# Big weights in 28 transfers of 256 KB; recurrence and spike products of slots 16 to 28 over 32 columns, and one unread product of 192 columns

## The edit

- `STAGE` goes from 1024 to 512 columns: 28 transfers of 256 KB instead of 14 of 512 KB. Each of the seven staging buffers holds two of them. They are sent at steps 0, 1, 3, 5, 7, ... (7j/4) instead of 0, 3, 6, ...; the last one at step 47 instead of 39.
- The router weights and the next part of x are sent before the third and the fifth transfer (steps 3 and 7; before: 3 and 6).
- The gates of the first chunk go out between the transfers, ahead of the first whose step is 41 or later; the rest of the small weights and of x follow after the last transfer.
- In slots 16 to 28 the products of the recurrence take 8 steps, that is 32 columns, and so do the spike products once 8 steps are there (24 columns at first). The additional columns are not read.
- In those slots, but for the ones with `s % 8 == 0` (18 and 26), one product of 192 columns of a weight with itself goes to the third hidden bank; nobody reads it.

```diff
-STAGE, PIECE = 1024, 256
+STAGE, PIECE = 512, 256
 STAGES, PIECES = BIG_COLS // STAGE, BIG_COLS // PIECE
-STAGE_BUFS = 7
+STAGE_ROWS, STAGE_BUFS = 7, 14
 PIECES_FROM = 7
-STAGE_AT = [3 * j for j in range(STAGES)]
-ROUTER_BEFORE, X_NEXT_BEFORE, REST_AT = 1, 2, 62
+STAGE_AT = [7 * j // 4 for j in range(STAGES)]
+GATES_BEFORE = next(j for j, at in enumerate(STAGE_AT) if at >= 41)
+ROUTER_BEFORE, X_NEXT_BEFORE, REST_AT = 2, 4, 62
+
+KEPT_BUSY, BUSY_STEPS, BUSY_COLS = range(16, 29), 8, 192
...
 def steps_at(g):
 
-    return WARM_STEPS if g >= MOE_FROM[0] else 1
+    return WARM_STEPS if g >= MOE_FROM[0] else BUSY_STEPS if g in KEPT_BUSY else 1
...
-        rows = [sb(f"rows{j}", [P, TOKENS]) for j in range(STAGE_BUFS)]
-        stage = [r[:, 0:STAGE] for r in rows]
+        rows = [sb(f"rows{j}", [P, TOKENS]) for j in range(STAGE_ROWS)]
+        stage = [r[:, i * STAGE:(i + 1) * STAGE] for r in rows for i in range(STAGE_BUFS // STAGE_ROWS)]
...
-        ps_y = view(y_bank, P)
+        ps_y, ps_unread = view(y_bank, P), hid_bank[-1][:, 0:BUSY_COLS]
...
             for j in range(STAGES):
+                if j == GATES_BEFORE:
+                    gates_out(0)
                 wait(sp, h_hi_done, STAGE_AT[j])
...
+            def keep_busy():
+
+                products(ps_unread, [(wx_split[0][:, 0, 0:P], wx_split[0][:, 1, 0:BUSY_COLS])])
...
                     spike_step(s)
+                if g in KEPT_BUSY and s % SPIKE_STEPS:
+                    keep_busy()
```

More of the change, by code:

```diff
@@ L568, in _, with gates_out @@
             sp.dma_start(stream[:, :, PAD:PAD + RNN_TOK], x_t[:, :, 0:RNN_TOK]).then_inc(x_loaded, 16)
+            def gates_out(c):
+                sp.wait_ge(gate_ops, GATE_OPS * (c + 1))
+                n = CHUNK_TOKENS[c]
+                sp.dma_start(gates_dram[c % 2, 0:n], gates[c % 2][0:n]).then_inc(gates_stored, 16)
+                sp.wait_ge(gates_stored, 16 * (c + 1))
+                wait(sp, gated, N_ROUTED * (c - 1))
+                sp.dma_start(gates_all[c % 2][:, 0:n], gates_dram[c % 2, 0:n].rearrange("(o n) e -> o n e", o=1).broadcast_to((P, n, N_ROUTED))).then_inc(gates_loaded[c % 2], 16)
             for j in range(STAGES):
+                if j == GATES_BEFORE:
+                    gates_out(0)
                 wait(sp, h_hi_done, STAGE_AT[j])
@@ L578, in _ @@
                 sp.dma_start(stage[j % STAGE_BUFS], big_w[:, j * STAGE:(j + 1) * STAGE]).then_inc(stage_loaded[j % STAGE_BUFS], 16)
[L579 to L593, removed]
+            sp.wait_ge(gates_loaded[0], 16)
+            sp.dma_start(small[:, REST_FROM:], small_w[:, REST_FROM:]).then_inc(small_loaded, 16)
+            for j, (first, end) in enumerate(X_REST_PARTS):
+                sp.wait_ge(x_rest_loaded[j - 1] if j else small_loaded, 16)
+                sp.dma_start(stream[:, :, PAD + first:PAD + end], x_t[:, :, first:end]).then_inc(x_rest_loaded[j], 16)
+            for c in range(1, CHUNKS):
+                gates_out(c)
             for first, end in STORED:
```

## The program it belongs to

```python
x = x + L0(x)   # h = tanh(x_t @ Wx.T + h @ Wh.T), 256 steps in a row
x = x + L1(x)   # spiking layer, 256 steps in a row:
                #   u = a * (u - st) + (1 - a) * (x_t @ W + st @ Vz);  st = u > 1
x = x + L2(x)   # mixture of experts: 2 shared (silu(x w1) * (x w3)) w2, 8 routed gelu(x w1) w2,
                #   of which two are chosen for each token and weighted by gates
x = x + L3(x)   # 32 taps along time, projections, one scan over time, projection out
```

## Where the time went without the edit

| quantity | value |
|---|---|
| time, median of 3 runs | 370.52 us (367.87 to 371.14) |
| the profiled execution: its time, and the span of the slowest core in it | 368.82 us, 367.0 us |
| spans of the 8 cores | 362.5 to 367.0 us |
| PE busy | 338.6 us (92%) |
| DVE busy | 288.2 us (79%) |
| ACT busy | 257.1 us (70%) |
| GpSimd busy | 207.5 us (57%) |
| chain that ended last | PE 68%, DVE 12%, issue 6%, ACT 6%, GpSimd 4% |
| transfers of big weights | 14 of 512.0 KB, 4.6 us to landing |

### Profiler output for the unedited kernel

How to read it: one execution, slowest core, us unless ns; L and a number is a source line. 1 busy time by engine, 2 the same in 40 slices (tenths; PEclk the granted TensorE clock), 3 DMA queues, 4 the chain that set the end, 5 groups by cost and what they waited for, 6 DMA issues and landing times.

```text
span 367.0 us, 22374 instructions; the slowest of 8 cores (362.5 to 367.0 us)
## 1 busy us (share of the span) xinstructions
PE 338.6 (92%) x8902; PEld 326.3 (89%) x8902; DVE 288.2 (79%) x1667; ACT 257.1 (70%) x1227; POOL 207.5 (57%) x401
## 2 busy tenths in 40 slices
PE   2688898999899999999999999999999998998983
PEld 2587888999899999999999999999999997988873
DVE  3787699677456799876567798988878989989875
ACT  3455688666667678775666787887878777777714
POOL 2735357511551167437743487579545765898662
PEclk9999999999999999999999999999999999999997
DMA  7776443102000100010001000010001000100003
GB/s 177 230 204 188 122 143 90 32 4 62 4 4 4 62 4 4 5 48 21 4 4 59 6 3 4 6 63 5 2 4 63 5 4 5 60 31 4 3 0 117
DMA packets 7560, 17.07 MB, mean 47 GB/s; under 512 B 1824, under 2 KB 4000, under 8 KB 7456
## 3 DMA queue, kind: packets, MB, share of 16 engines
q1 hardware_dynamic: 7376, 15.64, 14.3%
q10 hardware_dynamic: 80, 0.00, 0.0%
HBM read 14.55 MB, written 1.08 MB: 43 GB/s over the span
## 4 chain that ended last, share of the span: by engine, by line
PE 68%; DVE 12%; issue 6%; ACT 6%; POOL 4%; DMA 1%; POOLq 0%; ACTq 0%; SPq 0%; DVEq 0%
PE rnn_bank L608 22%; PE hid_bank L608 19%; PE spike_bank L608 15%; PE y_bank L608 13%; DVE dve_bank L1053 2%; DVE hid_lo L1173 2%; POOL hid L1294 2%; DMA small<-small_w 1%; DVE w_split L1144 1%; ACT h_split L852 1%; POOL tap_sum L1305 1%; DVE h_split L1076 1%; DVE u_mem L1095 1%; DVE dve_bank L1095 1%; ACT hid L886 1%
## 5 line engine op out<-in xcount | busy, mean ns | idle before, releaser
L608 PE MATMUL rnn_bank<-h_split,wh_split 128*128 128x40 f16 (+1 forms) x3060 | 125.5, 179 | 10.3 <-ACT h_split L852 3.7
L608 PEld LDWEIGHTS rnn_bank<-h_split,wh_split 128*128 128x128 f16 x3060 | 107.0, 97 | 17.0 <-DVE h_split L1076 5.8
L608 PE MATMUL hid_bank<-stream_split,w_split 128*128 128x128 f16 (+1 forms) x1596 | 112.0, 214 | 0.3 <-issue 0.3
L608 PE MATMUL spike_bank<-spikes,v_split 128*128 128x40 f16 (+1 forms) x2040 | 91.0, 179 | 0.9 <-DVE spikes L1100 0.8
L608 PE MATMUL y_bank<-hid_hi,w_split 128*128 128x128 f16 (+1 forms) x864 | 89.6, 213 | 1.6 <-DVE stream L1182 1.2
L852 ACT ACTIVATE h_split<-rnn_bank 128x8 f16<-128x8 f32 x255 | 45.1, 177 | 64.7 <-PE rnn_bank L608 62.1
L608 PEld LDWEIGHTS hid_bank<-stream_split,w_split 128*128 128x128 f16 x1596 | 86.0, 98 | 0.6 <-issue 0.5
L1294 POOL TENSOR_TENSOR hid<-hid,gates_all 128x256 f32<-128x256 f32 (+1 forms) x72 | 58.7, 818 | 41.0 <-ACT hid L886 24.0
L1305 POOL TENSOR_TENSOR tap_sum<-tap_sum,tap_product 128x128 f32<-128x128 f32 (+3 forms) x114 | 64.9, 581 | 22.4 <-ACT tap_product L909 22.2
L608 PE MATMUL y_bank<-hid_lo,w_split 128*128 128x128 f16 (+1 forms) x432 | 73.9, 213 | 0.0
L1053 DVE SCALAR_TENSOR_TENSOR dve_bank<-stream,small,dve_bank 128x128 f32<-128x128 f32 (+3 forms) x212 | 73.2, 385 | 0.0
(11 more groups left out here) (157 smaller groups left out, 480.4 us busy)
## 6 DMA issues: line engine op xcount, KB each, us to landing
rows<-big_w SPq DMA_DIRECT2D x14, 512.0 KB, 4.6
gates_all<-gates_scratch SPq DMA_DIRECT2D x7, 512.0 KB, 3.9
small<-small_w SPq DMA_DIRECT2D x1, 772.0 KB, 7.7
stream<-x_t SPq DMA_DIRECT2D x2, 256.0 KB, 4.0
gates_all<-gates_scratch SPq DMA_DIRECT2D x2, 256.0 KB, 3.1
out_t<-stream SPq DMA_DIRECT2D x2, 256.0 KB, 2.8
small<-small_w SPq DMA_DIRECT2D x1, 384.0 KB, 3.9
stream<-x_t SPq DMA_DIRECT2D x1, 384.0 KB, 4.0
```

The source lines that it names most:

```text
L608: last = nc.tensor.matmul(out, w, v, start=first and j == 0, stop=j == len(pairs) - 1, skip_group_check=True)
```

## A guess before measuring

Up to slot 28 the recurrence's latency was taken to bound the kernel, later TensorE, busy 264.5 of 270 us. Terms of +0.2, -0.6, -2.1 and -0.2 us sum to -2.7 us: 367.8 us, range 364.2 to 371.0 us.

## Measured

Slower: a run takes 1.0% more time than it did.

The changed kernel takes 373.26 us (median of 8 runs, 372.08 to 375.82), the kernel before 369.99 us (8 runs, 367.87 to 371.14). The ratio is 1.0104 with a 95% interval of 1.0075 to 1.0133. The profiled execution of the changed kernel took 374.38 us. Four later runs of 381 to 385 us, in which cores of one die showed a lower granted clock (one of the wide products alone, three of the kernel before beside it), are left out of all that follows.

The account below looks back on a forecast made before the run.

Parts of the forecast that it names:

- The clock rises at about 28 us instead of 41.: From slot 16 on: wide and unread products make TensorE busier, bringing the rise from about 41 us to about 28.
- After the rise the twelve products of a recurrence step take 0.46 us instead of 0.55; seven slots save 0.6 us.: Seven slots left before 29, after the rise: the recurrence's twelve products save 0.09 us per slot, -0.6 us.
- The added work costs 0.2 us in the slots before the rise.: Six slots at the lower level: twelve 40-column products take 0.59 us against 0.55; 0.03 us per slot, +0.2 us.
- Slots 29 to 33 save 2.1 us.: Slots 29 to 33: some 54 products of 64 columns save 25 ns each, 100 narrower ones 11 ns; -2.1 us counted.
- The smaller transfers are worth 0.2 us, since no engine waits long for big weights.: Transfers of big weights: smaller ones land sooner, but waits show only 0.4 us spent on them; -0.2 us.
- The other side of the forecast: If the clock doesn't rise earlier, the unread product delays each recurrence step by 0.1 us: 371.8 us.

## Afterwards

### Why the prediction was wrong

The forecast was 367.8 us, 2.7 us under the 370.52 us then known for the kernel before; the kernel came out 1.0% slower than it, at 373.26 us.

**The main cause** is the new place of the gates in the transfer queue. The changed kernel sends the first chunk's gates between the transfers of big weights. Its sync engine waits for their store, and then the broadcast of the gates and the last four transfers, 1.25 MB, leave within 2.0 to 4.2 us by core and overlap; in the kernel before the broadcast left on every core after the last of the big weights had landed, and alone. Meanwhile a packet of instructions comes late: those of q8 start 5.4 to 9.6 us apart instead of at most 4.8 us. TensorE stands idle at slot 49 for 1.0 to 5.4 us, on every core, and goes on 1.0 to 1.5 us after the late packet has ended (in the kernel before no idle time from slot 44 to 54 is over 0.6 us). With that order of the gates alone put into the kernel before, with its large transfers and without the added products, the stop is there on every core, the mean span of the cores went from 366.5 to 368.6 us and the time by 0.5%; with the new transfers and this order, but without the added products, it went to 368.4 us and the time by 0.7%; with the same small transfers spread evenly and the gates after them it stayed at 366.5 us. So about 2 us of the changed kernel's 2.5 us of mean span (369.0 us, measured in another sitting) are these transfers on top of one another. The rest, about 0.5 us, is what the wide and the unread products cost alone (367.0 us), and that is within the uncertainty of its ratio (1.0016, 0.998 to 1.0052).

The steps, one by one. The lower level and the rise are read from the times of equal products in the kernel before: twelve of 64 columns took 0.81 us at 37.53 us and 0.51 us at 42.65 us. That TensorE is full from slot 29 on is read from the 5.92 of 6.00 us that it is busy from 35 to 41 us.

- **"The clock rises at about 28 us instead of 41."** Right as to the rise: the first record of a granted clock of 1.00 stands at 26.0 to 29.7 us on the 8 cores (37.0 to 41.2 us before; ahead of its first record a stretch reads 1.00 too, though its products take the longer time, in the kernel before twelve of 64 columns 0.81 us at 37.53 us). Missed: on five of the eight cores the clock fell back to 0.5 after 3.4 us and stayed there for 3.4 to 6.8 us, so that on them the slots just ahead of slot 29 ran at the lower level after all. With the wide products alone it rose at 38.2 to 40.5 us, so the unread product of 192 columns did it.
- **"After the rise the twelve products of a recurrence step take 0.46 us instead of 0.55; seven slots save 0.6 us."** This step failed. On the slowest core, at a granted clock of 1.00 and with the products at their quicker rate, TensorE's timeline shows:

```profile
29.22 0.27 PE L614 MATMUL rnn_bank<-h_split,wh_split 128*128 128x32 f16 x4 [0.30 <-DVE h_split L1088]
...
29.75 0.54 PE L614 MATMUL rnn_bank<-h_split,wh_split 128*128 128x32 f16 x12
30.14 0.35 PE L614 MATMUL spike_bank<-spikes,v_split 128*128 128x32 f16 x8
30.34 0.24 PE L614 MATMUL hid_bank<-wx_split 128*128 128x192 f16 x1
30.56 0.54 PE L614 MATMUL rnn_bank<-h_split,wh_split 128*128 128x32 f16 x12
```

  The unread product takes 0.24 us here and 0.32 us at the lower level, so the clock is up; yet the step's products still take 0.54 us and a step still comes every 0.81 us. Their last four need the low half of the state, which ScalarE's second tanh and a subtraction of VectorE make after the high half; the first row shows this wait in the open (the last four products of the step before, after 0.30 us of idle time that VectorE ended). In the step at 29.75 us the ninth product starts 81 ns after the eighth, all others but the second 25 ns apart. The 0.46 us were read from a stretch where experts' products stood between the steps and hid that wait. Nor do products as narrow as these gain much: in the kernel before, at the lower level, products of 4 columns start 27 ns apart. The step's period runs through TensorE, ScalarE and VectorE, and it was 0.81 us at both levels.
- **"The added work costs 0.2 us in the slots before the rise."** Not told apart from the step above: with the wide and unread products alone slots 18 to 28 took 9.71 us instead of 9.31, where the two terms together were to give a gain of 0.4; kernels without added products took 8.85 to 9.71 us there, so only the missing gain is sure.
- **"Slots 29 to 33 save 2.1 us."** Mis-sized. Its 0.30 us for twelve products of 64 columns is the difference of 0.81 and 0.51 us. Slots 28 to 34 took 7.07 us instead of 8.14, 1.1 us less, and 0.4 us of that came with the new transfers alone (7.71 us). With the products alone it was 8.12 us, nothing. What the forecast had no term for is that the unread product brings stops of its own: in slots 28 to 44 TensorE was idle without a semaphore for 2.0 us on the mean of the cores with both kinds of products alone, 0.9 us with the wide ones alone and 0.5 us before, and slots 34 to 48 took 15.09 us instead of 14.48.
- **"The smaller transfers are worth 0.2 us, since no engine waits long for big weights."** This step failed, and it decided the sign. The waits of engines for big weights were looked at, and they are indeed short (0.4 us). What was put at nothing is what else uses the same DMA engines, and what comes together in them once the gates stand in the middle of the queue. In place of a gain of 0.2 us the new transfers with their order of the gates cost 1.9 us of mean span (368.4 us against 366.5). From slot 18 to 48 they gain 1.0 us (8.85 + 7.71 + 14.39 = 30.95 us instead of 31.93), and then the stop takes back 4.9 us in eight slots (13.09 us instead of 8.20).
- **The other side of the forecast** (no early rise, and recurrence steps delayed by the unread product, 371.8 us) named the wrong danger; the clock did rise early, and the products alone took 370.96 us.

What stays open: the kernel with both the even transfers and the products took 372.57 us (ratio 1.0051, 1.0015 to 1.0086), while the first alone gave 1.0011 and the second 1.0016. Their sum, 1.0027, lies within that interval, so the two may simply add; both kernels with the products have the stops of slots 34 to 44. How the transfers hold up the packet of instructions isn't shown. The three kernels with the stop have up to 1379 KB under way at once after 40 us, the others at most 1024 KB, but among the cores neither this nor how tightly the transfers were sent orders the length of the stop, and whether the broadcast or the weights matter more was not tried. Nor was why the DMA engines moved only 67 GB/s while 0.72 busy.

### What to carry to other kernels

A wait and a transfer put into the middle of an in-order queue can lay the paced ones behind them on top of one another (here the broadcast and four transfers, 1.25 MB, left within 2.0 to 4.2 us by core): for each wait, ask which transfers fall due meanwhile and how many bytes are then under way at once. This long unrolled program has instruction packets on the same DMA engines as its data (71 packets of queue q8 in the changed kernel, 1.3% of the 16 engines' span, beside 16.2% for q1), and a transfer whose data the busiest engine doesn't wait for could still stop it (for 1.65 to 5.5 us on all cores with the gates ahead in the kernel before); look in the trace for idle time that no semaphore ended and compare the distances of the instruction packets. Before counting a faster clock as a gain, see whether the products or the other engines' part of the loop set the pace there.

### What the runs showed of the hardware

- TensorE's stops without a semaphore fall at fixed places of the program. On two cores or more at a time they come after 341, 466, 591, 714, 839, 963, 1087, 1211, 1335, 1459 and 1583 products, some 124 apart, in one or more of the eight kernels traced (give or take one product) and whatever work stands there. A packet of instruction queue q8 has 16384 bytes, and a late one ended 1.0 to 1.6 us before TensorE went on, on all 24 cores of the three kernels with the long stop at product 1211. On one core of the changed kernel 254 to 258 recorded products, weight loads and waits of TensorE lie from one of these places to the next (about 124 products, as many weight loads, and some waits). TensorE's 8913 products and 8913 weight loads over the 71 packets of q8 are 251 to a packet, and 256 with its 361 recorded waits; by this estimate from the counts of the trace, one packet holds what TensorE runs between two of these places. Many of these places show no stop, others one of 0.2 to 2.1 us, and with the gates' broadcast and 1 MB of weights under way together every core stops, for 1.0 to 5.5 us.
- The long stop of TensorE came with a second cost: in the changed kernel the granted clock fell to 0.5 for 3.4 or 6.8 us during the stop at slot 49 or just behind it on seven of eight cores, and six products of 64 columns then took 0.49 us instead of 0.34.
- The clock can fall while TensorE's row looks almost full: on five of eight cores it went from 1.00 to 0.5 between 29.4 and 32.0 us, while on the slowest core TensorE's row is busy for 12.23 of the 13.00 us from 22 to 35 us.
